# Two reorderings in an eight-core graph kernel: a gather ahead of a split on POOL, half an output ahead of two low parts on DVE

### Which function is being tuned?

```python
h = relu(layernorm(x))                         # per row of 1024
# neighbours: the columns with the largest column sums (the "hubs"), 8 of them
h = relu(gc(swap(h), adj_h, W=adj, b1))        # gc: (A/deg) @ (h @ W.T + b)
h = gc(h, adj_h, W=adj, b2)
x = x + swap(h)
```

### What was edited?

On POOL, the gather of sample 2's hub columns stands ahead of the high part of sample 1's first tile. On DVE, the output of the first half of sample 1's second tile stands ahead of sample 3's two low parts, and its second half stays behind them. No other instruction changes.

```diff
@@ POOL @@
             hubs += [hub_registers(pool, 2)]
             set_hubs_f32(0, hubs[0])
+            gather(pool, pool.tensor_copy, hubs[2], 2)
             g_high(1, 0)
-            gather(pool, pool.tensor_copy, hubs[2], 2)
             hubs += [hub_registers(pool, 3)]
             gather(pool, pool.tensor_copy, hubs[3], 3)
             set_hubs(1, hubs[1])
@@ DVE @@
             output(0, 1, (1,))
             output(1, 0)
+            output(1, 1, (0,))
             g_low(3, 0)
             g_low(3, 1)
-            output(1, 1)
+            output(1, 1, (1,))
             output(2, 0)
             flag_out()
             output(2, 1)
```

### What did one profiled run look like?

The page is one execution under the profiler, slowest core; times in us unless marked ns, Lnnn a source line. Parts: engine busy times, 40 slices in busy tenths (PEclk is TensorE's granted clock), DMA queues, the critical chain, the costliest instruction groups (busy, mean ns, idle before and its releaser), DMA issues.

```text
span 69.8 us, 1206 instructions; the slowest of 8 cores (68.7 to 69.8 us)
## 1 busy us (share of the span) xinstructions
PE 60.8 (87%) x306; PEld 30.7 (44%) x306; DVE 53.5 (77%) x155; ACT 46.1 (66%) x91; POOL 35.2 (50%) x107
## 2 busy tenths in 40 slices
PE   1998099999999999999999999997999999999000
PEld 1897084444354243574444444441443444446000
DVE  4766269899997988079988995999999699996200
ACT  0701600793999869959489899999999999300000
POOL 5000000736799799999996087099927925000000
PEclk9999999999999999999999999999999999999999
DMA  0787999997100000000000000000703910999840
GB/s 1 274 147 215 298 324 326 328 321 267 56 0 9 0 0 0 0 0 0 0 9 0 0 0 0 0 0 0 296 14 124 396 80 5 380 375 317 302 132 23
DMA packets 3170, 8.77 MB, mean 126 GB/s; under 512 B 340, under 2 KB 856, under 8 KB 3160
## 3 DMA queue, kind: packets, MB, share of 16 engines
q1 hardware_dynamic: 3008, 8.52, 36.1%
q10 hardware_dynamic: 152, 0.13, 0.6%
HBM read 4.46 MB, written 4.19 MB: 124 GB/s over the span
## 4 chain that ended last, share of the span: by engine, by line
PE 53%; ACT 11%; DMA 10%; issue 8%; DVE 5%; POOL 3%; ACTq 1%; SPq 1%; POOLq 0%; DVEq 0%
PE ps_ring L1239 23%; PE ps_ring L1209 21%; DMA adj_sb<-adj 10%; PE ps_cs L1173 6%; ACT g_f L617 3%; PE ps_ring L1283 2%; ACT fv L569 2%; POOL g_split L490 1%; ACT h_split L590 1%; DVE bq L898 1%; ACT g_f L602 1%; POOL hub_p L336 1%; SPq L349 1%; ACT gt L635 1%; ACT hub_p L672 1%
## 5 line engine op out<-in xcount | busy, mean ns | idle before, releaser
L1239 PE MATMUL ps_ring<-g_split,w_t 128*128 128x512 f16 (+1 forms) x78 | 15.9, 363 | 0.4 <-POOL g_split L490 0.4
L584 ACT ACTIVATE h_f<-x_sb,nmr,rstd 128x1024 f32<-128x1024 f32 x8 | 9.9, 1238 | 2.4 <-DVE nmr L846 1.7
L1239 PEld LDWEIGHTS ps_ring<-g_split,w_t 128*128 128x128 f16 x78 | 7.5, 98 | 8.9 <-issue 1.2
L965 DVE SCALAR_TENSOR_TENSOR h_f<-ps_ring,sc,x_sb 128x512 f32<-128x512 f32 (+1 forms) x16 | 10.6, 706 | 0.8 <-PE ps_ring L1239 0.6
L809 DVE BATCH_NORM_STATS2 stats<-x_sb 128x6 f32<-128x512 f32 x16 | 10.7, 677 | 0.7 <-DMA x_sb<-x 0.6
L1209 PE MATMUL ps_ring<-h_split,w_t 128*128 128x512 f16 x48 | 10.5, 379 | 0.0
L457 POOL TENSOR_TENSOR h_split<-h_f,h_split 128x1024 f16<-128x1024 f32 x4 | 8.4, 2126 | 0.2
L954 DVE SCALAR_TENSOR_TENSOR g_split<-g_f,q,g_split 128x1024 f16<-128x1024 f32 x6 | 7.5, 1276 | 0.7 <-ACT g_split L643 0.7
L617 ACT ACTIVATE g_f<-g_f,bq,sc 128x1024 f32<-128x1024 f32 x6 | 7.4, 1231 | 0.2 <-DVE bq L898 0.2
L1209 PE MATMUL ps_ring<-h_f,w_t 128*128 128x512 f32 x16 | 7.4, 605 | 0.0
L575 ACT ACTIVATE std<-meanvar,eps_t 128x1 f32<-128x1 f32 x8 | 2.3, 292 | 7.6 <-DVE meanvar L814 7.5
(11 more groups left out here) (123 smaller groups left out, 93.4 us busy)
## 6 DMA issues: line engine op xcount, KB each, us to landing
x_sb<-x SPq DMA_DIRECT2D x7, 512.0 KB, 11.2
out<-h_f SPq DMA_DIRECT2D x6, 512.0 KB, 3.2
out<-h_f SPq DMA_DIRECT2D x3, 256.0 KB, 3.7
x_sb<-x SPq DMA_DIRECT2D x2, 256.0 KB, 3.2
adj_sb<-adj SPq DMA_DIRECT2D x1, 256.0 KB, 6.9
out<-h_f SPq DMA_DIRECT2D x1, 128.0 KB, 3.6
out<-h_f ACTq DMA_DIRECT2D x1, 128.0 KB, 4.1
bias_rows<-b ACTq DMA_DIRECT2D x2, 1.0 KB
```

The costliest lines, as they stand in the source:

```text
L584: nc.scalar.activation(h_f32[:, n, k], x_sb[:, n, k], ACT.Relu, bias=nmr[:, n, k:k + 1], scale=rstd[:, n, k:k + 1], accum_out=h_sum[:, k, ...
L965: V.scalar_tensor_tensor(result[:, n, m, cols], place(n, m, cols), sc2[:, m:m + 1], x_sb[:, n, m, cols], ALU.mult, ALU.add).then_inc(s_o[n ...
L1239: ins = MM(place(n, m, cols), w[:, m * P:(m + 1) * P], src[:, cols], start=z == 0, stop=z == len(terms) - 1)
```

### What were the times without the change?

| what | before |
|---|---|
| time, median of 3 runs | 71.28 us (70.99 to 71.62) |
| the profiled execution's own time | 71.73 us |
| its span on the slowest core (core 4) | 69.8 us |
| spans of the 8 cores | 68.7 to 69.8 us |
| PE busy | 60.8 us (87%) |
| DVE busy | 53.5 us (77%) |
| ACT busy | 46.1 us (66%) |
| POOL busy | 35.2 us (50%) |
| granted TensorE clock, mean of core 4 | 1.000 |

### Faster or slower?

Faster: a run takes 0.55% less time than it did.

Timed side by side in 21 runs each, the kernel took 71.05 us after the change (70.61 to 71.77) and 71.35 us before (70.99 to 72.01). The ratio is 0.9945, 95% interval 0.9925 to 0.9965. It is small, 0.2 to 0.4 us. The prediction had said 71.2 us and 0 to 0.1 us off.

What follows compares the result with a forecast made beforehand. The prediction took TensorE to bound the kernel in both places. POOL's swap moving TensorE's start by at most 0.1 us and DVE's half output filling a wait summed to 0 to 0.1 us off 71.28: 71.2 us, range 70.7 to 71.7.

Steps and rivals of the forecast that it cites:

- TensorE is the bound in both places: TensorE multiplies without a gap from 48.72 to 54.06 us and from 54.11 to 64.66; only wait near the change 0.40 us.
- POOL's swap takes place ahead of an idle time and gains at most 0.1 us: Sample 2's gather starts near 41.35, sample 3's still at 45.41 after POOL's idling; TensorE's start at 48.72 moves 0.1 us at most.
- the strongest way to the slower side: DVE's copies hold POOL's gather until 42.49; low parts 0.9 us later, TensorE's sample 1 about 0.5 us later, giving 71.8 us.
- The gather of sample 3 takes 2.05 us because it meets DVE's second low part of sample 1: On POOL from 45.41: eight copies take 2.05 us, against 1.04 for sample 2, waiting for DVE's low part running meanwhile.
- The half output fits into DVE's wait: On DVE, about 0.7 us of output fills the 0.73 us wait for ACT; low parts start within 0.05 us of 54.81.
- The step that failed: DVE's outputs behind the low parts come 0.7 us earlier, but last outputs wait for TensorE's end at 64.66; sum 0 to 0.1 us.

Runs made afterwards that it cites:

- a kernel that kept its gain: The kernel after, with an idle 0.68 us DVE instruction ahead of the last half output of sample 2's second tile: 71.15 us, ratio 0.9973.

### Why was the prediction right in TensorE's part and missed the stores?

**The main cause.** The change gains 0.2 to 0.4 us of 71.35 (ratio 0.9945, 0.9977 and 0.9963 in three trials) because DVE finishes outputs 0.7 us sooner, so that three stores of 512 KB leave 0.7 us sooner, and what comes last ends sooner. From the issue of the last store to the end of the span (the tail) the cores took 4.77 us before and 4.28 after. Two things end there, and both came sooner: the landing of the last store, 4.20 us behind its issue before and 3.77 after, and the drain at the end of DVE's list, 4.52 us behind the issue before and 3.94 after. The drain was the later one on all eight cores before. With DVE's part alone the ratio was 0.9971 and 0.9969 in two trials; with the whole change, but DVE delayed by 0.68 us behind the last low parts, so that all three stores left at their old times, it was 0.9992 (0.9959 to 1.0024) and the tail 4.78 us. On that chip the three medians were 71.84 us so, 71.50 with the whole change and 71.65 with DVE's part alone. With DVE's order kept and the three stores held back by waits on SyncE the kernel took 71.85 us, where DVE's part alone took 71.52 on the same chip. The intervals of the ratios overlap, so it is the two tests together that point to the stores' leaving time. How it works upon the end is not shown: the DMA engines' load around the last issue (199 GB/s with the change, 300 before) does not settle it, as a kernel that kept its gain had 307.

**TensorE is the bound in both places: right.** Its products of sample 1 began 7.51 us behind its first product of the second layer before, 7.54 us after, and the last store was issued 24.01 and 24.04 us behind it.

**POOL's swap takes place ahead of an idle time and gains at most 0.1 us: right.** The prediction put the end of the high part near 43.6 us, where its own terms add up to 43.5, and DVE's first low part within 0.2 us of its old start. That part started 2.61 us behind the common start before and 2.66 after. The gather of sample 2 started 0.4 us behind TensorE's first product of the second layer, when DVE's first copy had ended, and took 1.06 us beside DVE's second copy. DVE's copies from PSUM did not hold POOL up, so the strongest way to the slower side did not occur. The idle time ahead of sample 3's gather fell from 2.28 to 1.66 us, and that gather started no sooner. With POOL's part alone the ratio was 1.0009 (0.9979 to 1.0038).

**The gather of sample 3 takes 2.05 us because it meets DVE's second low part of sample 1: consistent.** It took 2.08 us after, with one of its eight copies 1.2 us long and the others 0.19, and that low part, 1.28 us long, still ran beside it. The Trainium skill, SBUF — State Buffer, section "SBUF: two separate sides", says that a DVE instruction with two inputs in SBUF and a GpSimd instruction that reads SBUF exclude each other for a whole instruction; the long copy agrees with that, and no run here took the low part away to prove it.

**The half output fits into DVE's wait: right.** The low parts of sample 3 started 13.60 us from the same start in both kernels, and the wait of 0.73 us is gone from their row.

**The step that failed.** The prediction said of the outputs behind the low parts that they come 0.7 us earlier, "but TensorE waits for none of them, and the last outputs wait for TensorE's end". Both halves are true, and the conclusion of 0 to 0.1 us does not follow: an output is also what a store waits for, and the span ends only when the last store has landed and DVE's drain has come. The prediction followed each output to TensorE and none to the DMA queue, and put nothing for the time behind TensorE's end. The page before had the signs:

```profile
DMA  0787999997100000000000000000703910999840
GB/s 1 274 147 215 298 324 326 328 321 267 56 0 9 0 0 0 0 0 0 0 9 0 0 0 0 0 0 0 296 14 124 396 80 5 380 375 317 302 132 23
```

In the four slices from 59.4 us on, the DMA engines were 80% busy or more, at 302 to 380 GB/s, and the 256 KB stores took 3.7 us to land where the 512 KB stores took 3.2. The term left out measured 0.2 to 0.4 us. The Trainium skill, DMA: Bandwidth & Descriptors, section "Latency and other measured facts", says that the access latency of HBM, which it holds to be most of a DMA's fixed cost, grows under high load. The landing times here (3.7 us after 4.1 for the 128 KB store that is issued last, with fewer bytes in flight) go the same way, though they don't separate latency from queueing.

**What stays open.** Which of the three stores counts most. Leaving out the first of them in the kernel before gained nothing (ratio 1.0010), and making only the third late lost nothing that could be seen (0.9973), which points to the second or to the first two together; no run moved the second alone. Nor is it settled what sets DVE's last drain. In the kernels with an added instruction or wait it came up to 1.25 us behind SyncE's. When the three stores were held by waits on SyncE, the ratio was 1.0023, but the last store landed after 3.76 us, no later than with the change, while DVE's drain came after 4.66 us, not 3.94. The traces have one clue: on every core of all eleven of them a block of instructions of 8 KB, moved by the DMA engines, ended 1.1 to 1.6 us ahead of that drain. It ended 3.24 us behind the last issue before and 2.68 after. That the drain waits for the block fits this and was not tried. A rival is left with it: any change of a list also changes when its instructions are fetched, and no run held that fixed.

### What carries over to other kernels?

When an instruction moves earlier on an engine that the bound doesn't wait for, follow its result to the DMA queue as well: a store that leaves sooner can shorten the end of the kernel. Read the tail by itself, from the issue of the last store to the end of the span, compare the landing times of the last stores with those of earlier and larger ones, and look at which engine's drain comes last. A difference under half a per cent needs both kernels on one chip and more than one trial: the kernel before alone took 71.35, 71.77, 71.47 and 71.82 us in four sets of runs, and the same pair gave ratios of 0.9945, 0.9977 and 0.9963.

### What did the runs show of the hardware?

- The issue of SyncE's last store took 1.4 to 2.3 us before (core 1: 63.35 to 65.42) where the other stores took 0.33 us each, and 0.4 us on most cores of the three kernels with an added wait or instruction. A block of instructions of 16 KB was being fetched by the DMA engines meanwhile, beside the stores: on core 0 before it was under way from 63.81 to 65.85 us, and the issue ended at 66.23. Wherever the issue was long, it ended 0.2 to 0.4 us behind the end of that block. That the one waits for the other was not tried.
- After DVE's last output its drain came only 3.5 to 4.9 us behind the last issue of a store, before and after, though DVE has no store to wait for. Between the two stands a branch around code that isn't run. The Trainium skill, Runtime: NRT & Kernel Launch, section "Instruction fetch mechanics", says that a taken branch to code outside the window that is held makes the engine wait for a DMA that fetches it; the 8 KB block in the trace, which ended 1.1 to 1.6 us ahead of the drain, agrees, and no run here took the branch away.
- Half the bytes of a store are not half its landing time: the 128 KB store that was issued last took 3.7 us, the 256 KB stores 2.7 us and the 512 KB stores 3.3 us in the same profile (medians of core 0 after).
